# Gating stage of a two-layer mixture-of-experts kernel: the first 12 products on VectorE instead of GpSimd

**Profiler page.** One profiled execution on the slowest core, in us unless ns is written; L12 is line 12 of the kernel. 1 busy time (PEld: TensorE's weight loads), 2 busy tenths in 40 slices (PEclk: granted clock), 3 DMA queues, 4 the chain that ended last, 5 costly groups with the idle time before them and its releaser, 6 DMA issues. The chain is left out here.

```text
span 1822.5 us, 34561 instructions
## 1 busy us (share of the span) xinstructions
PE 1599.4 (88%) x9650; PEld 1239.4 (68%) x9650; DVE 1377.4 (76%) x3710; ACT 1031.1 (57%) x2457; POOL 669.7 (37%) x842
## 2 busy tenths in 40 slices
PE   5997887889936777999999999987899999998896
PEld 4885666689934564554555555544799999877775
DVE  6899999366667869999888888823666666667777
ACT  2664564356646750665676767674566666543443
POOL 2655688400047613212247676610000000066662
PEclk8998899989976995999999999998999999999998
DMA  9433457744436885322436454424864444355552
GB/s 345 131 87 95 105 133 174 247 132 133 131 114 195 289 318 133 68 64 70 108 95 176 139 165 151 131 58 147 270 190 134 134 132 133 113 171 162 173 165 74
DMA packets 279591, 272.72 MB, mean 150 GB/s; under 512 B 121769, under 2 KB 248426, under 8 KB 277356
## 3 DMA queue, kind: packets, MB, share of 16 engines
q1 hardware_dynamic: 255672, 215.41, 40.2%
q0 software_dynamic: 18432, 50.36, 9.1%
q10 hardware_dynamic: 5332, 4.96, 0.8%
HBM read 136.84 MB, written 133.69 MB: 148 GB/s over the span
## 5 line engine op out<-in xcount | busy, mean ns | idle before, releaser
L1940 ACT ACTIVATE ca_PT<-ca_psS 128x512 f32<-128x512 f32 (+3 forms) x768 | 336.4, 494 | 203.5 <-PE ca_psS L1977 198.6
L1480 POOL DMA_INDIRECT g_y<-ys_scratch,pos x128 | 125.1, 977 | 427.1 <-POOLq L73 356.0
L1856 DVE CUSTOM_DVE_ANT_0 ca_masked_row<-ca_psM,mask_row 128x384 f32<-128x384 f32 (+3 forms) x512 | 224.2, 486 | 44.8 <-PE ca_psM L1960 42.8
L1977 PE MATMUL ca_psS<-ca_QS,ca_KS 128*128 128x512 f32 (+1 forms) x480 | 175.3, 369 | 1.4 <-ACT ca_PT L1940 1.4
L1860 DVE TENSOR_REDUCE ca_part<-ca_psM 128x1 f32<-128x512 f32 x256 | 163.5, 684 | 16.9 <-PE ca_psM L1960 15.6
L1989 PE MATMUL ca_psO<-ca_PT,ca_VA 128*17 128x512 f32 (+3 forms) x1536 | 161.6, 493 | 6.1 <-ACT ca_OT L1932 6.1
L1960 PE MATMUL ca_psM<-ca_KS,ca_QS 126*128 126x512 f32 (+2 forms) x480 | 159.8, 381 | 5.0 <-DVE ca_part L1856 3.8
L803 PE MATMUL fa_psO<-fa_weighed,ident 128*128 128x256 f32 x512 | 130.9, 414 | 37.0 <-DVE fa_weighed L589 36.9
L1977 PEld LDWEIGHTS ca_psS<-ca_QS,ca_KS 128*128 128x128 f32 x480 | 90.6, 190 | 87.6 <-ACT ca_PT L1940 58.5
L391 POOL DMA_INDIRECT xs_scratch<-x_sb,pos x128 | 124.6, 973 | 55.9 <-ACT ca_PT L1940 34.2
L803 PEld LDWEIGHTS fa_psO<-fa_weighed,ident 128*128 128x128 f32 x512 | 103.9, 208 | 58.5 <-DVE fa_weighed L589 43.2
(11 more groups left out here) (271 smaller groups left out, 4620.6 us busy)
## 6 DMA issues: line engine op xcount, KB each, us to landing
xs_scratch<-fa_blank SPq DMA_DIRECT2D x32, 640.0 KB, 4.9
x_sb<-xs_scratch SPq DMA_DIRECT2D x143, 128.0 KB, 2.1
ys_scratch<-x_sb SPq DMA_DIRECT2D x143, 128.0 KB, 1.7
xs_scratch<-fa_blank SPq DMA_DIRECT2D x32, 384.0 KB, 6.6
spare<-qk_scratch SPq DMA_DIRECT2D x24, 512.0 KB
ca_QS<-qk_scratch SPq DMA_DIRECT2D x20, 512.0 KB
ca_KS<-qk_scratch SPq DMA_DIRECT2D x20, 512.0 KB
x_sb<-in_ffn SPq DMA_DIRECT2D x16, 608.0 KB, 4.1
```

Source lines behind the costliest of these rows:

```text
L1480: pool.indirect_dma_start(y[:, t % R, k, :], None, y_dram, bass.IndirectOffsetOnAxis(pos[:, t, k:k + 1], 0)).then_inc(got[t % R], 16)
L1856: ins = dve.tensor_tensor_reduce(masked_row[:, (n * NU + u) % BANKS, h * w:(h + 1) * w], bank[:, h * w:(h + 1) * w], mask_row[:, CHUNK - w ...
L1940: act.activation(PT[:, s % PTS, h, off:CHUNK], psS[(GH * s + h) % BANKS][:, off:CHUNK], ACT.Exp)\
L1977: pe.matmul(psS[tile % BANKS][:, off:CHUNK], KS[slot][:, h, kt * P:(kt + 1) * P], QS[slot][:, h, c * CHUNK + off:(c + 1) * CHUNK], start=T ...
```

**Starting point.**

| what | value |
|---|---|
| time, median of 3 runs | 1822.14 us (1820.26 to 1829.56) |
| the profiled execution's own time | 1824.24 us |
| its span | 1822.5 us |
| mean granted TensorE clock | 0.943 of full speed |
| busy share: TensorE, VectorE, ScalarE, GpSimd | 88%, 76%, 57%, 37% |
| the gating stage, from its first instruction to the next stage | about 521 to 690 us |
| first work of TensorE in the stage | 549.42 us |

**Task.**

```python
xn = layernorm(x)
s = L0_attn(xn)                      # linear attention
g = silu(L0_ffn(xn))                 # 8 experts, top 2
x = x + s * g                        # <- the gating stage
xn = layernorm(x)                    # <- the gating stage
s = L1_attn(xn)                      # causal softmax attention, 16 heads
g = silu(L1_ffn(xn))                 # 16 experts, top 4, and a shared one
x = x + s * g

# L0_ffn, top 2 of 8 experts
out = topk_w[:, 0] * y[expert 0] + topk_w[:, 1] * y[expert 1]
# L1_attn, its projections
Q, K, V = xn @ Wq.T + bq, xn @ Wk.T + bk, xn @ Wv.T + bv
```

**Modification.** For tiles 0 to 11 (`AHEAD` = 8 + 5 - 1 = 12) the product of gate and attention rows is computed by VectorE, directly before the residual addition that uses it. GpSimd issues only gathers for these tiles; before its first product, that of tile 12, it waits until VectorE has done all twelve. From tile 12 on everything is as before.

```diff
--- before.py
+++ after.py
@@ -1192,6 +1192,7 @@
 
     BUFS, RING, KEPT = 4, 3, 8
     R, BASE, QK_LAG = len(got), 8, 5
+    AHEAD = BASE + QK_LAG - 1
     assert BUFS == TPC == QK_TILES and R == BUFS
     NV = HID + RW1
     with phase(nc, shared) as (ctx, block):
@@ -1241,6 +1242,10 @@
                 gather(pool, y_dram, pos, y[:, t % R, :, :], t, TOP0, got[t % R])
 
             def product(t):
+                if t < AHEAD:
+                    return
+                if t == AHEAD:
+                    pool.wait_ge(mul_done, AHEAD)
                 pool.wait_ge(gate_done, t + 1)
                 pool.tensor_tensor(s_sb[:, t, :], s_sb[:, t, :], c[:, t % BUFS, :], ALU.mult).then_inc(mul_done, 1)
             steps((0, rows), (2, product))
@@ -1253,6 +1258,9 @@
                 dve.scalar_tensor_tensor(a, y[:, t % R, 1, :], wts[:, t, 1:2], a, ALU.mult, ALU.add).then_inc(comb_done, 1)
 
             def residual(t):
+                if t < AHEAD:
+                    dve.wait_ge(gate_done, t + 1)
+                    dve.tensor_tensor(s_sb[:, t, :], s_sb[:, t, :], c[:, t % BUFS, :], ALU.mult).then_inc(mul_done, 1)
                 dve.wait_ge(mul_done, t + 1)
                 dve.tensor_tensor(x_sb[:, t, :], s_sb[:, t, :], x_sb[:, t, :], ALU.add).then_inc(sum_done, 1)
                 dve.wait_ge(sum_done, t + 1)
```

**Predicted.** GpSimd was taken to set the pace in the gating stage's opening. TensorE starting 3.6 us earlier plus 2 us from shorter steps gave a 5.6 us lead, carried to the end: 1816.5 us, range 1811.5 to 1821.5.

**Effect.** The kernel needs nearly the same time, 0.31% less.

The changed kernel takes 1815.31 us (median of 20 runs, 1812.29 to 1820.23), the kernel before 1821.45 us over 20 runs of its own (1816.12 to 1829.56). The ratio is 0.9969, with a 95% interval of 0.9960 to 0.9979: by the ratio 5.6 us less, between 3.8 and 7.3 us; the two medians themselves lie 6.1 us apart.

The account below looks back on a forecast made before the run.

Parts of the forecast that it names:

- The first term: Opening of the gating stage: four products of 0.6 us plus a 1.2 us wait removed, so TensorE starts about 3.6 us earlier.
- The pace of the gathers: Opening of the gating stage: a tile's pair of gathers costs about 2.5 us instead of 3.15 us, 0.6 us less.
- The second term: Steps up to tile 12: from 3.5 us a step to about 3.1 us, limited by VectorE, giving 2 us more.
- an offset: Front of the stage: VectorE gets a 0.4 us multiply per tile but loses most of a collision (addition 1.10 against 0.59 us).
- The lead was carried: From step 13 on: the change removes nothing, and the 5.6 us lead is carried to the stage's and kernel's end.
- The feared way to the other side: Steps 8 to 14: VectorE pays the multiply in full and saturated DMA eats the front's lead, leaving 1823 us.
- the forecast of a difference within 0.5%: Whole kernel: time within 0.5% of before, chance 0.82; faster by over 0.5% had 0.14, slower 0.04.

**Why the prediction was right, and where its steps were off.**

**The main cause.** The time fell by 5.6 us because GpSimd no longer multiplies between the gathers that feed the whole stage. Three things go with its products: their own time, their wait for ScalarE's gate, and a collision in which VectorE's residual addition lasts up to 1.48 us instead of 0.42 us while GpSimd multiplies. With the products gone from the first 12 tiles, TensorE starts 3.5 us earlier and its first Q and K features come 6.3 us earlier (41.04 instead of 47.36 us into the stage). The attention that follows begins 6.75 us earlier (165.24 instead of 171.99 us). TensorE's first matmul for the features, before and after:

```profile
568.83 0.63 PE L121 MATMUL gp_psK<-gp_XT_hi,wqk_hi 128*128 128x512 f32 x1
```

```profile
560.96 0.63 PE L121 MATMUL gp_psK<-gp_XT_hi,wqk_hi 128*128 128x512 f32 x1
```

The stage starts at 521.47 us before and at 519.92 us after. The cause is shown by putting things back: with products of the same size on unrelated data on GpSimd, beside VectorE's real ones, the kernel took 1822.11 us and the features were back at 47.28 us. That run puts back time and collision together. With fills of the same length, which put back GpSimd's time alone, the features were at 43.75 us and the kernel took 0.9991 of the time before, instead of 0.9969.

**What the 6.3 us consist of.** A path through four kernels takes the three things away in turn. It starts from the kernel before, with its features at 47.36 us:

1. GpSimd's product stays, on unrelated data, but waits for nobody: 44.53 us. The wait for ScalarE's gate, ahead of the next gathers, was worth at least these 2.8 us net: the collision grew in this kernel, its first 12 residual additions taking 14.2 us together instead of 10.6 us.
2. GpSimd does a fill of about the same length, and VectorE multiplies, behind its own wait for the gate: 43.75 us. Without the collision, but with the multiplication on VectorE, 0.8 us are gained.
3. GpSimd does nothing but gather, which is the change: 41.04 us. GpSimd's bare time was worth 2.7 us.

At the stage's end the same three steps give 4.3, -0.1 and 2.6 us. Each number is from one profile, and the shares depend on the order in which things are taken away.

**The first term, TensorE's start, was right in its sum, in part by luck.** The prediction took 3.6 us from four products of 0.6 us and a first wait of 1.2 us ahead of tile 6's gathers; the trace shows 3.5 us. But the gathers gave less than that: the combination of tile 6's rows, VectorE's work on them, came 2.9 us earlier (21.97 instead of 24.89 us). The other 0.5 us VectorE gained between that combination and TensorE's start, where its addition of 1.41 us, in collision with a product, became two operations of 0.42 and 0.43 us. The prediction had no term for that at this place. The kernel before, then the changed one:

```profile
546.36 0.48 DVE L1253 SCALAR_TENSOR_TENSOR gp_c<-gp_y,wts,gp_c 128x256 f32<-128x256 f32 x1 [0.46 <-ACT gp_c L1306]
546.76 1.41 DVE L1257 TENSOR_TENSOR x_sb<-s,x_sb 128x256 f32<-128x256 f32 x1
```

```profile
541.89 0.48 DVE L1258 SCALAR_TENSOR_TENSOR gp_c<-gp_y,wts,gp_c 128x256 f32<-128x256 f32 x1 [0.17 <-ACT gp_c L1314]
542.29 0.42 DVE L1263 TENSOR_TENSOR s<-s,gp_c 128x256 f32<-128x256 f32 x1
```

The 1.2 us of the first wait came out: with GpSimd's product on unrelated data, waiting for nobody, TensorE started 1.15 us earlier. With only the first four products put back on GpSimd, TensorE started at 27.75 us, as before. The pace of the gathers was a little off: a tile takes 2.6 us (combinations of tiles 3 and 6 at 14.2 and 22.0 us) instead of the predicted 2.5 us. The gathers now also run into their ring of four tiles. The waits of GpSimd in the changed kernel from 530 to 570 us (total, times, longest):

```profile
POOL gp_y L1186 <- issue: 6.4, 21, 0.3
POOL s L1250 <- DVE s L1263: 5.9, 1, 5.9
POOL gp_y L1186 <- DVE gp_c L1258: 1.2, 4, 0.3
```

Line 1186 waits four times for VectorE's combination, which frees a place in `gp_y`.

**The second term was sized too small.** For steps 8 to 12 the prediction expected VectorE to limit at 3.1 us a step, a figure it gave no working for, and 2 us of gain. The step fell from 3.53 to 2.92 us, and the gain from TensorE's start to the features was 2.9 us. The term that was mis-sized is the limit of VectorE. With the multiplication left out altogether the step was 2.74 us and the features came 1.0 us earlier still, so the twelve multiplications, 5.0 us of work, cost 1.0 us there. So VectorE limits these steps only in part: the multiplication added 0.18 us to a step, not its full 0.42 us. VectorE is the busiest engine in that stretch:

```profile
540.00:550.00 10.00, 3.03 (x11) 2.05 (x11) 8.92 (x27) 7.48 (x15) 7.64 (x8) 0.50 0.51 150
550.00:560.00 10.00, 7.06 (x28) 5.93 (x29) 9.62 (x29) 7.83 (x20) 7.63 (x8) 0.50 0.63 178
```

These are windows of the changed kernel. VectorE, the third number, is busy for 9.62 of 10 us between 550 and 560 us; before it was 6.84 us there, with the work about 5 us less far on.

**The collision was counted only as an offset.** The prediction saw that the residual addition takes 1.10 us in the front and took its end as an offset to the new multiplication. It is a source of gain of its own: with the kernel before and a fill in the place of GpSimd's product, all else left as it was except that nobody multiplied, the features came 1.5 us earlier, in one profile. How it looks in the kernel before, in its timeline:

```profile
540.39 1.47 DVE L1257 TENSOR_TENSOR x_sb<-s,x_sb 128x256 f32<-128x256 f32 x1
540.84 0.73 POOL L1245 TENSOR_TENSOR s<-s,gp_c 128x256 f32<-128x256 f32 x1
```

And with a fill on GpSimd at the same place, beside VectorE's multiplication:

```profile
541.89 0.42 DVE L1268 TENSOR_TENSOR s<-s,gp_c 128x256 f32<-128x256 f32 x1
542.28 0.76 POOL L1250 MEMSET gp_idle<- 128x768 f32 x1
542.35 0.43 DVE L1270 TENSOR_TENSOR x_sb<-s,x_sb 128x256 f32<-128x256 f32 x1
```

VectorE's 0.42 us become 1.47 us beside a product and stay 0.42 and 0.43 us beside a fill. The Trainium skill, page "SBUF — State Buffer", section "Who interferes with whom", states that a VectorE instruction with two inputs in SBUF contends with a GpSimd instruction that reads SBUF, and not with one that only writes it. The trace agrees on both counts.

**The lead was carried, as predicted.** The prediction expected nothing to be gained or lost from step 13 on. The lead was 6.3 us at the features, 6.8 us at the stage's last VectorE work and 6.75 us at the start of the attention. TensorE's clock moved along: in both kernels the first features run at the granted clock of 0.50 (1.2 GHz), at 0.63 us per matmul, and become faster about 1.7 us after the first of them, at 570.5 and at 562.7 us. The feared way to the other side, VectorE paying in full and the lead lost under the saturated DMA, did not come. The measured 1815.31 us are 1.2 us from the predicted 1816.5 us, and the forecast of a difference within 0.5% held. That the 5.6 us of the ratio equal the 5.6 us of the forecast is luck in part: the trace's lead is 6.3 to 6.8 us, and the interval of 3.8 to 7.3 us holds both.

**What stays open.** With four products back on GpSimd a lead of 3.8 us at the features became 1.7 us at the stage's end, although the code of the later steps is the same; its ratio was 0.9994 (0.9979 to 1.0009). It went between the combination of tile 17, still 4.3 us ahead of before, and that of tile 26, 2.4 us ahead. One profile doesn't show whether that is chance, but swings of this size occur without a change: the kernel with products on unrelated data, 0.3 us ahead at tile 17 and 0.1 us behind at tile 31, was 2.3 us behind at tile 28. Most ratios also give less than the leads in the profiles: 5.6 us against 6.75 us for the change, and 1.6 us against 4.2 us with the fills. For the whole change the 20 runs are the better measure.

**What to carry to other kernels.**

Look at what stands in one engine's stream between the instructions that feed everybody: a short operation there costs its own time, its wait for a late partner, and what it does to the engine beside it. Here these were 2.7, 2.8 and about 1.5 us for 12 products, each read from another pair of kernels, so that they don't add up exactly. An operation of 0.73 us on GpSimd was worth moving to VectorE, though this made VectorE the busiest engine of the stretch: there it takes 0.42 us, and the twelve cost 1.0 us up to the features. The Trainium skill, page "GPSIMD Engine Reference", section "Engine selection", advises VectorE for elementwise work on two inputs, as GpSimd is about twice as slow; here it was 0.73 us against 0.42 us.

**What the runs showed of the hardware that was not expected.**

The collision can cost VectorE more than GpSimd's operation is recorded to last. Without waits on GpSimd, its product of 0.73 us stretched VectorE's addition from 0.42 to 1.46 us on average over seven tiles, by 1.04 us, and the addition had begun 0.4 us earlier. In the timeline of the kernel before in which GpSimd's product waits for nobody:

```profile
543.87 1.49 DVE L1263 TENSOR_TENSOR x_sb<-s,x_sb 128x256 f32<-128x256 f32 x1
544.34 0.73 POOL L1248 TENSOR_TENSOR gp_idle<-s 128x256 f32<-128x256 f32 x1
```

The addition begins 0.47 us before the product and ends 545.36 - 545.07 = 0.29 us after it, although alone it would have been over in 0.42 us. GpSimd's product kept its 0.73 us. What keeps VectorE waiting before the product's recorded start isn't in the trace, and the profile's spans on GpSimd are rough, so the product may have begun before its record says so; a gather stands directly ahead of it on GpSimd, but gathers beside fills didn't slow VectorE's operations on two inputs.

The loss isn't always VectorE's alone. With idle products on GpSimd beside VectorE's multiplications, four products that were recorded 0.3 to 0.7 us ahead of the multiplication they met took 0.97 to 1.00 us instead of 0.73 us, and those multiplications 0.61 to 0.95 us instead of 0.42 us. In the changed kernel the product of tile 12 took 0.96 us, while VectorE's addition, recorded 0.05 us ahead of it, kept its 0.43 us.
